# Graph kernel on one core: smaller units of pairs, and one gate product for a whole row

## The chip, the cores and the metric

The kernel runs on one core of one Trainium2 chip. The metric is device time in microseconds (us) of one execution. The five engines that matter are TensorE (PE in the profile, its weight loads PEld), VectorE (DVE), ScalarE (ACT), GpSimd (POOL) and SyncE (SP), which here issues every DMA.

## The reference, cut to what matters

Eight batches of 2048 nodes with 64 channels. `adj` is 8 x 2048 x 2048 in f32. For each batch:

```python
h = relu(layernorm(x))
# layer 0
Ws  = 0.5 * (adj + adj.T)
K   = Ws * sigmoid(U @ U.T)               # gate, the same for all batches
d   = rsqrt(max(K.sum(-1), 1e-12))
x   = x + w_scale * ((K * d[:, None] * d[None, :]) @ h)
h   = relu(layernorm(x))
# layer 1
h   = h @ W;  lh = leaky_relu(h, 0.2)
e   = (lh @ a[:64])[:, None] + (lh @ a[64:])[None, :]
dj  = 0.8 * adj + 0.2 * e
att = softmax(where(dj > 0, dj, -1e12), axis=1)
out = x + relu(att @ h)
```

## The kernel before

All data is f32. A matrix of 2048 x 2048 is cut into 16 tile rows of 128 partitions, and each row into 16 blocks of 128 columns. K is symmetric, so of row r only the blocks r to 15 are made; the blocks to the left of the diagonal are turned over from earlier rows by TensorE.

**Layer 0, row r.** The host lays `adj` and its transpose side by side in units, `pairs`. A unit covers up to UNIT = 8 blocks of one row, so rows 0 to 7 have two units and rows 8 to 15 one: 24 units a batch. SP loads unit n into one of PAIR_SLOTS = 3 buffers of 2048 columns once the sum of unit n-3 is done (`load_pairs_behind`, L224). GpSimd adds the two halves into `k_rows` (`sum_unit`, L311). VectorE multiplies the sum with the gate in place, unit by unit, and sums it along the row into `deg_part` (`k_unit`, L450). TensorE turns blocks of the finished row (L818), ScalarE copies them into `left` and sums them (L615), VectorE adds the partial sums into the degree (`degree`, L461 and L464), GpSimd raises it to the power -0.5 (`invert_degree`, L320; this column is called pow below), ScalarE scales the row's nodes with it (L625), and TensorE multiplies (L839). `k_rows` holds eight rows: row r+8 lies where row r was.

**Layer 1, row j.** A row of the transposed `adj` is loaded into one of four buffers (`adjt`, L235). VectorE adds the source term over 2048 columns (`logits`, L489). ScalarE takes exponentials in four chunks of 512 into PSUM (L699), VectorE masks and sums each chunk (`masked`, L499), forms the total and inverts it (L507, L512), ScalarE scales the row of `hidden` (L710) and TensorE multiplies (L914).

**The order.** Layer 1 of batch b, layer 0 of batch b+1 and the first sums of batch b+2 run in one hand-written order, `step(b)`: a loop over j = 1 to 15. `ROWS_AT` says which layer-0 rows stand at which j (rows 1 and 2 at j=1, 3 and 4 at j=2, and so on to j=9). `SUM_IN` and `SUMS_AHEAD_AT` say after which row or j GpSimd sums which units; `SUMS_AHEAD_END` has the two units that it sums at the end of a step. There GpSimd runs, in this order: the first of them, `lone` (L358, then five dependent halvings L365, whose last releases TensorE's L922), the second, `normalize` of the next batch but one (L349, L351), `add_layer1` (L373), and then the next step's pow of row 0 and its sums. Each engine works its own queue in order. A pow of row r-2 stands in GpSimd's queue ahead of the sums of row r's entry. ScalarE's `scale_row` (L625) stands ahead of exponentials of layer 1 in its queue, so late pows hold those up, and with them VectorE's L499. The sums ahead in j = 8 to 15 exist in steps 0 to 5, layer 0's rows in steps 0 to 6; step 7 is layer 1 alone. Ahead of step 0 a stretch of about 145 us makes the gates, layer 0 of batch 0 and the first sums of batch 1.

Of the kernel before, what the change touches and what calls it, by code (L numbers as in the profile page):

```python
# [18 lines left out]
ALU = mybir.AluOpType  # L19
ACT = mybir.ActivationFunctionType  # L20
AX_X = mybir.AxisListType.X

P = 128
# [76 lines left out]
def gnn_program(nc, x, pairs, adj_t, u_t, consts, out):  # L100
    with ExitStack() as ctx:  # L101
# [19 lines left out]
        deg_part = sb("deg_part", TILES * 6)  # L121
# [34 lines left out]
        s_k = sem("k_units_made")  # L156
# [62 lines left out]
        def _(sp):  # L219
# [30 lines left out]
            def step(b, l0, more):  # L250
# [11 lines left out]
                if more:  # L262
                    load_pairs_behind(b + 2, SUMS_AHEAD_END[:1], False)
                if l0:
                    load_adjt_behind(b, TILES - 1, False)
                if more:
                    load_pairs_behind(b + 2, SUMS_AHEAD_END[1:], False)
# [23 lines left out]
        def _(pool):  # L291
            def sum_unit(b, n):
# [4 lines left out]
                if r >= UNIT:  # L297

                    if r == UNIT:
                        pool.wait_ge(s_filled, work_base(b) + TURN_AT[UNIT])  # L300
                    pool.wait_ge(s_mm0, TILES * b + r - UNIT + 1)
# [116 lines left out]
            for r in range(2, TILES + 2):  # L418
                if r + 1 < UNIT:
                    sum_row(0, r + 1)  # L420
                row(0, r, UNITS_OF[r + 1] if r + 1 in range(UNIT, TILES) else [])
# [12 lines left out]
            sum_unit(1, AHEAD - 1)  # L434
# [5 lines left out]
        def _(dve):  # L440
            def k_unit(b, n):

                r, c0, c1 = UNITS[n]
                dve.wait_ge(s_sum, len(UNITS) * b + n + 1)
                if b == 0:
                    dve.wait_ge(s_drained, GATE_TURNS_BY[r])
                at, w = (c0 - r) * P, (c1 - c0) * P
                col = 6 * r + (1 if r >= UNIT or c0 > r else 0)
                k = k_rows[:, K_AT[r] + at:K_AT[r] + at + w]
                nc.vector.tensor_tensor_reduce(k, k,  # L450
                                               gate[:, GATE_AT[r] + at:GATE_AT[r] + at + w],
                                               0.5, 0.0, ALU.mult, ALU.add,
                                               deg_part[:, col:col + 1]).then_inc(s_k, 1)

            def degree(b, r):
# [3 lines left out]
                dve.wait_ge(s_k, len(UNITS) * b + UNITS_OF[r][-1] + 1)  # L459
# [545 lines left out]
```

## Time and profile before

| | |
|---|---|
| median of 3 runs | 1274.47 us (1273.24 to 1274.99) |
| the profiled execution's own time | 1273.1 us |
| its span, first to last instruction | 1271.3 us |
| DVE busy | 1092.1 us, 86% |
| PE busy | 882.1 us, 69% |
| POOL busy | 843.4 us, 66% |
| ACT busy | 666.1 us, 52% |
| DMA | 286.37 MB, mean 225 GB/s |

The share of an engine is its busy time over the span. An instruction that has started and waits for something inside the machine counts as busy, so a busy share can hold waiting; this matters in this kernel, and is seen when the same form of instruction takes very different times. Each row of the profile's lists of groups gives busy time and the mean duration of one instruction in ns, and then the idle time of the engine just before them with what ended it.

### The profile page before, as it was taken

What the parts mean: (1) busy time and instruction counts of PE and PEld (TensorE: products, weight loads), DVE (VectorE), ACT (ScalarE), POOL (GpSimd) and SP (SyncE); (2) the same over time, 40 slices, a digit from 0 to 9 for tenths busy, and PEclk for the clock granted to TensorE, in tenths of its full rate; (3) what the DMA queues carried; (4) which work ended last, traced back from release to release, by engine and by line L of the source; (5) the groups of instructions that cost most, each with busy time, mean ns of one, the idle gap of its engine ahead of it and who ended that gap; (6) DMA issues with size and microseconds to landing.
All of it is one profiled execution on the core that took longest, in us unless ns stands there. A gap on an engine that the chain in (4) does not pass through costs nothing. (4 is left out here: it accounts for less than half of the span.)

```text
span 1271.3 us, 13677 instructions
## 1 busy us (share of the span) xinstructions
PE 882.1 (69%) x3888; PEld 375.7 (30%) x3888; DVE 1092.1 (86%) x2386; ACT 666.1 (52%) x1546; POOL 843.4 (66%) x454
## 2 busy tenths in 40 slices
PE   7793579565984668745895658856797458947554
PEld 3351234132331324312341323322242123413111
DVE  4623798999989999899989999899998999896994
ACT  5351348543665447644585436654376435755543
POOL 5958776669767687577766797676876777532002
PEclk9896699787996879867997879968798789979677
DMA  6857457755685656774667566866566656443551
GB/s 221 285 180 293 169 214 266 276 206 225 220 321 223 245 209 225 271 269 179 249 261 282 200 228 215 329 225 236 207 245 264 256 192 238 158 165 132 200 184 47
DMA packets 48635, 286.37 MB, mean 225 GB/s; under 512 B 5408, under 2 KB 7584, under 8 KB 21920
## 3 DMA queue, kind: packets, MB, share of 16 engines
q1 hardware_dynamic: 48560, 285.50, 60.9%
q8 instruction: 31, 0.51, 0.2%
q14 instruction: 44, 0.36, 0.1%
HBM read 281.28 MB, written 4.19 MB: 225 GB/s over the span
## 5 line engine op out<-in xcount | busy, mean ns | idle before, releaser
L699 ACT ACTIVATE exps<-adjt,low 128x512 f32<-128x512 f32 x512 | 332.6, 685 | 170.6 <-DVE adjt L499 170.4
L499 DVE SCALAR_TENSOR_TENSOR adjt<-adjt,dst,exps 128x512 f32<-128x512 f32 x512 | 361.3, 743 | 39.8 <-ACT exps L699 37.5
L311 POOL TENSOR_TENSOR k_rows<-pair 128x1024 f32<-128x1024 f32 (+1 forms) x192 | 373.7, 1956 | 25.2 <-PE work L818 18.9
L914 PE MATMUL acc<-adjt,weighed 128*64 128x512 f32 x1024 | 301.5, 721 | 106.1 <-ACT weighed L710 105.6
L489 DVE CUSTOM_DVE_ANT_0 adjt<-adjt,src_row 128x2048 f32<-128x2048 f32 x128 | 341.4, 2667 | 16.9 <-ACT src_row L679 7.6
L320 POOL TENSOR_TENSOR deg_inv<-deg,minus_half 128x1 f32<-128x1 f32 x128 | 201.5, 1576 | 132.8 <-DVE deg L464 132.6
L450 DVE CUSTOM_DVE_ANT_0 k_rows<-k_rows,gate 128x1024 f32<-128x1024 f32 (+1 forms) x192 | 246.4, 1307 | 29.3 <-POOL k_rows L311 24.7
L839 PE MATMUL acc<-k_rows,scaled 128*64 128x512 f32 (+3 forms) x640 | 189.9, 603 | 56.6 <-ACT scaled L625 56.6
L839 PE MATMUL acc<-left,scaled 128*64 128x512 f32 (+3 forms) x576 | 159.3, 541 | 26.7 <-ACT scaled L625 25.5
L615 ACT ACTIVATE left<-work 128x512 f32<-128x512 f32 (+3 forms) x288 | 147.7, 517 | 40.7 <-PE work L818 40.5
L818 PE MATMUL work<-cst,k_rows 128*128 128x128 f32 x960 | 147.5, 288 | 24.3 <-ACT left L615 10.8
L914 PEld LDWEIGHTS acc<-adjt,weighed 128*64 128x64 f32 x1024 | 75.2, 160 | 263.9 <-ACT weighed L710 149.6
L625 ACT ACTIVATE scaled<-x_norm,deg_inv 128x64 f32<-128x64 f32 x128 | 44.4, 347 | 206.8 <-POOL deg_inv L320 188.4
L818 PEld LDWEIGHTS work<-cst,k_rows 128*128 128x128 f32 x960 | 105.6, 144 | 158.1 <-issue 115.1
L358 POOL TENSOR_TENSOR hidden<-hidden,flag 128x1024 f32<-128x1024 f32 x8 | 18.2, 2273 | 146.5 <-ACT weighed L710 146.5
L839 PEld LDWEIGHTS acc<-k_rows,scaled 128*64 128x64 f32 x640 | 63.7, 148 | 97.5 <-ACT scaled L625 59.3
L349 POOL TENSOR_TENSOR ln_var<-ln_var,minus_half 128x16 f32<-128x16 f32 x16 | 58.5, 3655 | 44.8 <-DVE ln_var L480 44.0
L839 PEld LDWEIGHTS acc<-left,scaled 128*64 128x64 f32 x576 | 40.1, 135 | 91.4 <-ACT scaled L625 52.0
L889 PE MATMUL work<-left,cst 128*128 128x512 f32 x64 | 45.2, 871 | 30.4 <-DVE left L518 30.4
L710 ACT ACTIVATE weighed<-hidden,total_inv 128x64 f32<-128x64 f32 x128 | 43.6, 341 | 33.7 <-DVE total_inv L512 29.9
L873 PE MATMUL work<-cst,x_norm 128*128 128x128 f32 x64 | 15.7, 427 | 62.2 <-POOL x_norm L351 62.2
L615 ACT ACTIVATION_READ_ACCUMULATOR left<-work 128x1 f32 x288 | 56.9, 198 | 0.0
(63 smaller groups left out, 807.1 us busy)
## 6 DMA issues: line engine op xcount, KB each, us to landing
adjt<-adj_t SPq DMA_DIRECT2D x128, 1024.0 KB, 5.7
pair<-adj_pairs SPq DMA_DIRECT2D x80, 1024.0 KB, 5.6
pair<-adj_pairs SPq DMA_DIRECT2D x16, 896.0 KB, 4.6
pair<-adj_pairs SPq DMA_DIRECT2D x16, 768.0 KB, 6.5
pair<-adj_pairs SPq DMA_DIRECT2D x16, 640.0 KB, 4.0
pair<-adj_pairs SPq DMA_DIRECT2D x16, 512.0 KB, 3.9
pair<-adj_pairs SPq DMA_DIRECT2D x16, 384.0 KB, 3.6
x_in<-x_rows SPq DMA_DIRECT2D x8, 512.0 KB, 6.7
```

The source lines that it names most:

```text
L311: nc.gpsimd.tensor_tensor(k_rows[:, at:at + w], p[:, 0:w], p[:, w:2 * w], ALU.add).then_inc(s_sum, 1)
L320: nc.gpsimd.tensor_tensor(deg_inv[:, r:r + 1], deg[:, r:r + 1], minus_half[:, r:r + 1], ALU.pow).then_inc(s_deg, 1)
L349: nc.gpsimd.tensor_tensor(ln_var[:, :], ln_var[:, :], minus_half[:, :], ALU.pow).then_inc(s_rstd, 1)
L450: nc.vector.tensor_tensor_reduce(k, k, gate[:, GATE_AT[r] + at:GATE_AT[r] + at + w], 0.5, 0.0, ALU.mult, ALU.add, deg_part[:, col:col + 1] ...
L489: nc.vector.tensor_tensor_reduce(a, a, src_row[:, :], -0.8, 3.0e38, ALU.add, ALU.min, low[:, j:j + 1]).then_inc(s_t, 1)
L499: nc.vector.scalar_tensor_tensor(a, a, dst[:, j:j + 1], exps[:, (q % 2) * CHUNK:(q % 2 + 1) * CHUNK], ALU.is_lt, ALU.mult, part_sum[:, 4 * ...
L615: nc.scalar.activation(left[:, at:at + w], bank(k)[:, 0:w], ACT.Identity, accum_out=deg_part[:, 6 * r + 2 + g:6 * r + 3 + g]).then_inc(s_d ...
L699: nc.scalar.activation(exps[:, (q % 2) * CHUNK:(q % 2 + 1) * CHUNK], adjt[j % ADJT_SLOTS][:, q * CHUNK:(q + 1) * CHUNK], ACT.Exp, bias=low ...
L818: t = pe.transpose(bank(k)[:, (c % 4) * P:(c % 4 + 1) * P], k_rows[:, at:at + P], ident)
L839: m = pe.matmul(acc[:, a - lo:z - lo], lw, rhs, start=(r == 0), stop=(r == TILES - 1 and n == len(parts) - 1))
L889: pe.matmul(bank(W_SRC + k), cst[:, C_SRC + k // 2:C_SRC + k // 2 + 1].to_broadcast([P, P]), left[:, at:at + HALF], start=True, stop=True) ...
L914: m = pe.matmul(chunk_of(acc1, q), weighed[j % 2][:, :], adjt[j % ADJT_SLOTS][:, q * CHUNK:(q + 1) * CHUNK], start=(j == 0), stop=False)
```

## The change

UNIT goes from 8 blocks to 4 and PAIR_SLOTS from 3 to 5. A batch then has 40 units instead of 24, each of at most 512 columns of sum, and the five buffers hold 1024 columns each. The length after which `k_rows` is used again stays eight rows; it now has a name of its own, REUSE. VectorE's product with the gate is made once for a whole row, of up to 2048 columns, and waits for the last unit of the row; `deg_part` needs five columns a row instead of six, and the semaphore of the products counts rows. The lists of the order are written anew in the smaller units. Their blocks stay where they were but for these: of row 5 the blocks 9 to 12 are summed after row 2's pow entry and no longer at the end of the step before, and the last two blocks of row 6 one entry earlier; the two units at the end of a step are now the last four blocks of row 4 (as before) and the first four of row 5 (before: eight).

```diff
-UNIT = 8
+UNIT = 4
+REUSE = TILES // 2
-PAIR_SLOTS = 3
+PAIR_SLOTS = 5
...
-K_IN = {r: [r] if r >= UNIT else [r + 1] if r + 1 < UNIT else [] for r in range(TILES)}
-SUM_IN = {r: UNITS_OF[r + 1] for r in range(UNIT - 1, TILES - 1)} | {2: [11, 12], 3: [13, 14], 4: [15]}
-SUMS_AHEAD_AT = {8: [0], 9: [1], 10: [2], 11: [3], 12: [4], 13: [5, 6], 14: [7], 15: [8]}
-SUMS_AHEAD_END = [9, 10]
+K_IN = {r: [r] if r >= REUSE else [r + 1] if r + 1 < REUSE else [] for r in range(TILES)}
+SUM_IN = {r: UNITS_OF[r + 1] for r in range(REUSE - 1, TILES - 1)} | {2: UNITS_OF[5][1:] + UNITS_OF[6], 3: UNITS_OF[7][:2],
+                                                                       4: UNITS_OF[7][2:]}
+SUMS_AHEAD_AT = {8: UNITS_OF[0][:2], 9: UNITS_OF[0][2:], 10: UNITS_OF[1][:2], 11: UNITS_OF[1][2:], 12: UNITS_OF[2][:2],
+                 13: UNITS_OF[2][2:] + UNITS_OF[3][:2], 14: UNITS_OF[3][2:], 15: UNITS_OF[4][:2]}
+SUMS_AHEAD_END = UNITS_OF[4][2:] + UNITS_OF[5][:1]
...
-            def k_unit(b, n):
-                r, c0, c1 = UNITS[n]
-                dve.wait_ge(s_sum, len(UNITS) * b + n + 1)
+            def k_row(b, r):
+                dve.wait_ge(s_sum, len(UNITS) * b + UNITS_OF[r][-1] + 1)
                 if b == 0:
                     dve.wait_ge(s_drained, GATE_TURNS_BY[r])
...
+                w = (TILES - r) * P
+                k = k_rows[:, K_AT[r]:K_AT[r] + w]
+                nc.vector.tensor_tensor_reduce(k, k, gate[:, GATE_AT[r]:GATE_AT[r] + w], 0.5, 0.0, ALU.mult, ALU.add,
+                                               deg_part[:, 5 * r:5 * r + 1]).then_inc(s_k, 1)
```

## Rows read from the trace of the kernel before

**Rows 1.** The page: span, and each engine's busy time, share and instructions.

```profile
span 1271.3 us, 13677 instructions
...
PE 882.1 (69%) x3888; PEld 375.7 (30%) x3888; DVE 1092.1 (86%) x2386; ACT 666.1 (52%) x1546; POOL 843.4 (66%) x454
```

**Rows 2.** Stretches: length, each engine's busy time (instructions), PEclk, DMA share, GB/s.

```profile
293.00:441.00 148.00, 104.02 (x472) 45.28 (x474) 137.11 (x298) 79.89 (x188) 108.33 (x56) 0.84 0.64 239
...
359.00:368.50 9.50, 9.50 (x58) 4.82 (x56) 6.13 (x20) 7.89 (x24) 4.33 (x3) 1.00 0.68 264
...
368.00:431.00 63.00, 35.91 (x128) 14.61 (x124) 58.85 (x115) 30.98 (x57) 42.38 (x18) 0.78 0.63 237
...
375.00:382.00 7.00, 1.94 (x8) 0.48 (x8) 6.81 (x12) 2.94 (x6) 4.12 (x2) 0.93 1.00 406
```

**Rows 3.** Groups of instructions, forms kept apart, whole span.

```profile
L489 DVE CUSTOM_DVE_ANT_0 adjt<-adjt,src_row 128x2048 f32<-128x2048 f32 x128 | 341.4, 2667 | 16.9 <-ACT src_row L679 7.6 <-issue 4.6 <-DMA adjt<-adj_t 4.3
...
L311 POOL TENSOR_TENSOR k_rows<-pair 128x1024 f32<-128x1024 f32 x80 | 211.6, 2650 | 25.2 <-PE work L818 18.9 <-DMA pair<-adj_pairs 6.2
...
L450 DVE CUSTOM_DVE_ANT_0 k_rows<-k_rows,gate 128x1024 f32<-128x1024 f32 x80 | 146.9, 1843 | 24.3 <-POOL k_rows L311 19.8 <-ACT gate L782 4.5
```

**Rows 4.** Timelines of POOL and DVE, 446 to 453 us: start, duration, instruction.

```profile
446.62 1.90 POOL L351 TENSOR_TENSOR x_norm<-x_norm,ln_var 128x1024 f32<-128x1024 f32 x1
448.48 3.32 POOL L373 TENSOR_TENSOR left<-left,x 128x1024 f32<-128x1024 f32 x1
...
447.31 2.30 DVE L450 CUSTOM_DVE_ANT_0 k_rows<-k_rows,gate 128x1024 f32<-128x1024 f32 x1
...
449.53 2.95 DVE L450 CUSTOM_DVE_ANT_0 k_rows<-k_rows,gate 128x640 f32<-128x640 f32 x1
```

**Rows 5.** Timelines: sums of POOL, products and L489 of DVE that met nothing.

```profile
439.20 2.35 POOL L311 TENSOR_TENSOR k_rows<-pair 128x1024 f32<-128x1024 f32 x1
...
420.96 1.27 POOL L311 TENSOR_TENSOR k_rows<-pair 128x512 f32<-128x512 f32 x1
...
382.36 2.29 DVE L489 CUSTOM_DVE_ANT_0 adjt<-adjt,src_row 128x2048 f32<-128x2048 f32 x1
...
430.73 1.21 DVE L450 CUSTOM_DVE_ANT_0 k_rows<-k_rows,gate 128x1024 f32<-128x1024 f32 x1
...
459.24 0.68 DVE L450 CUSTOM_DVE_ANT_0 k_rows<-k_rows,gate 128x512 f32<-128x512 f32 x1
```

**Rows 6.** Second half of a step: L489's stretch alone, then timelines of POOL and DVE.

```profile
368.00:441.00 73.00, 24.03 (x16) 0.80 0.66 247
...
372.21 4.68 POOL L311 TENSOR_TENSOR k_rows<-pair 128x1024 f32<-128x1024 f32 x2
...
375.15 3.89 DVE L489 CUSTOM_DVE_ANT_0 adjt<-adjt,src_row 128x2048 f32<-128x2048 f32 x1
...
410.53 1.80 DVE L474 TENSOR_SCALAR ln_mean<-ln_mean 128x16 f32<-128x16 f32 x1
```

**Rows 7.** Timelines of POOL, DVE and ACT across the turn of a step.

```profile
431.34 2.36 POOL L358 TENSOR_TENSOR hidden<-hidden,flag 128x1024 f32<-128x1024 f32 x1 [9.12 <-ACT weighed L710]
441.65 4.89 POOL L349 TENSOR_TENSOR ln_var<-ln_var,minus_half 128x16 f32<-128x16 f32 x1
...
440.23 1.34 DVE L480 TENSOR_SCALAR ln_var<-ln_var 128x16 f32<-128x16 f32 x1
...
459.76 0.35 ACT L625 ACTIVATE scaled<-x_norm,deg_inv 128x64 f32<-128x64 f32 x1 [4.59 <-POOL deg_inv L320]
...
461.19 0.75 DVE L499 SCALAR_TENSOR_TENSOR adjt<-adjt,dst,exps 128x512 f32<-128x512 f32 x1 [1.26 <-ACT exps L699]
```

**Rows 8.** Timeline of DVE in the stretch ahead of the steps.

```profile
27.26 3.09 DVE L450 CUSTOM_DVE_ANT_0 k_rows<-k_rows,gate 128x1024 f32<-128x1024 f32 x1 [7.32 <-POOL k_rows L311]
```

**Rows 9.** DMA issues of pairs: KB each, median us from issue to landing.

```profile
pair<-adj_pairs SPq DMA_DIRECT2D x80, 1024.0 KB, 5.6
...
pair<-adj_pairs SPq DMA_DIRECT2D x16, 512.0 KB, 3.9
```

More of the change, by code:

```diff
@@ L120, in gnn_program @@
         weighed = [sb(f"weighed{i}", CH) for i in range(2)]
-        deg_part = sb("deg_part", TILES * 6)
+        deg_part = sb("deg_part", TILES * 5)
         deg = sb("deg", TILES)
@@ L155, in gnn_program @@
         s_sum = sem("pairs_summed")
-        s_k = sem("k_units_made")
+        s_k = sem("k_rows_made")
         s_degp = sem("degrees_summed")
@@ L262, in step @@
                 if more:
-                    load_pairs_behind(b + 2, SUMS_AHEAD_END[:1], False)
+                    load_pairs_behind(b + 2, SUMS_AHEAD_END[:2], False)
                 if l0:
@@ L266, in step @@
                 if more:
-                    load_pairs_behind(b + 2, SUMS_AHEAD_END[1:], False)
+                    load_pairs_behind(b + 2, SUMS_AHEAD_END[2:], False)
                 sp.wait_ge(s_out, b + 1)
@@ L296, in sum_unit @@
                 again = b > 0
[L297 to L301, printed above, removed]
+                if r >= REUSE:
+                    if r == REUSE:
+                        pool.wait_ge(s_filled, work_base(b) + TURN_AT[REUSE])
+                    pool.wait_ge(s_mm0, TILES * b + r - REUSE + 1)
                 elif r == 0 and first and again:
@@ L418, in _ @@
             for r in range(2, TILES + 2):
-                if r + 1 < UNIT:
+                if r + 1 < REUSE:
                     sum_row(0, r + 1)
-                row(0, r, UNITS_OF[r + 1] if r + 1 in range(UNIT, TILES) else [])
+                row(0, r, UNITS_OF[r + 1] if r + 1 in range(REUSE, TILES) else [])
             pool.wait_ge(s_cst, 16)
@@ L433, in _ @@
             normalize(2)
-            sum_unit(1, AHEAD - 1)
+            for n in UNITS_OF[5][:1]:
+                sum_unit(1, n)
             for b in range(BATCH):
@@ L458, in degree @@
                     dve.wait_ge(s_drained, work_base(b) + TURN_AT[r] + TURNS[r])
-                dve.wait_ge(s_k, len(UNITS) * b + UNITS_OF[r][-1] + 1)
-                first = 6 * r + (1 if r >= UNIT else 0)
-                nc.vector.tensor_reduce(deg[:, r:r + 1], deg_part[:, first:6 * r + 2 + TURNS[r]], AX_X,
+                dve.wait_ge(s_k, TILES * b + r + 1)
+                nc.vector.tensor_reduce(deg[:, r:r + 1], deg_part[:, 5 * r:5 * r + 1 + TURNS[r]], AX_X,
                                         ALU.add).then_inc(s_degp, 1)
@@ L467, in make_k @@
                 for r in rows:
-                    for n in UNITS_OF[r]:
-                        k_unit(b, n)
+                    k_row(b, r)
             def mean(n, source):
@@ L615, in left_row @@
                     nc.scalar.activation(left[:, at:at + w], bank(k)[:, 0:w], ACT.Identity,
[L616 removed]
+                                         accum_out=deg_part[:, 5 * r + 1 + g:5 * r + 2 + g]).then_inc(s_drained, 1)
             def scale_row(b, r):
@@ L810, in turn_row @@
             def turn_row(b, r, turns):
-                pe.wait_ge(s_k, len(UNITS) * b + UNITS_OF[r - 1][-1] + 1)
+                pe.wait_ge(s_k, TILES * b + r)
                 for g in range(TURNS[r])[turns]:
```

8 lines of the change are left out of this document (removed).

## The prediction

> **What bounds the kernel now.** I read the page first: VectorE is busy for 86% of the span [rows 1]. Then the stretches. A whole step lasts 148 us, VectorE is busy for 137.11 of them and GpSimd for 108.33 [rows 2], so VectorE sets most of a step. The exception to see is 359 to 368.5 us, rows 12 to 14 of layer 0: TensorE is busy for all of 9.50 us and VectorE for 6.13. What VectorE gains ahead of that stretch is partly waited away in it.
>
> Third, the groups and the timelines, for what VectorE is busy with. Its product of 1024 columns takes 1.21 us when nothing is in its way [rows 5] and 1843 ns in the mean of 80; L489 has a mean of 2667 ns [rows 3], against 2.29 us where it stands alone [rows 5]. The timelines show why [rows 4]. The product that starts at 447.31 ends at 449.61, 1.09 us after GpSimd's L351 ended (448.52); alone it needs 1.21. Then it is GpSimd's turn to wait: L373 should need what the 1024-column sum needs, 2.35 us [rows 5], and takes 3.32, until 451.80. The next product, 640 columns, starts at 449.53 and ends at 452.48, 0.68 us after L373. So an operation of GpSimd and one of these of VectorE never run at once: whichever starts second waits, marked busy, until the first is through, and they take turns. L499, which reads its second operand from PSUM, keeps its 0.75 us [rows 7]. The waiting in the products of 1024 columns is 146.9 - 80 x 1.21 = 50.1 us, that in L489 is 341.4 - 128 x 2.29 = 48.3 us [rows 3, 5]: about 98 us of VectorE's 1092, and other forms come on top.
>
> **The change, part by part.** The sum is made against the span of 1271.3 us; the profiled execution took 1273.1, 1.4 below the median of 1274.47, to which I add the result.
>
> (a) *Smaller sums, second half of a step (j = 8 to 15).* The eight L489 from 368 to 441 us are busy 24.03 us [rows 6]; alone they need 18.3, so 5.7 are waiting. An example: two sums of 1024 run from 372.21 to 376.89, L489 starts at 375.15 and takes 3.89, 1.60 of it behind the second sum [rows 6]. A 16-column operation, L474, takes 1.80 us, which I put at 1.6 us behind a sum. Of these 7.3 us a step, most stand behind sums. A sum of 512 takes 1.27 [rows 5], about half of 2.35. VectorE then waits for the rest of a half piece, takes its turn, and GpSimd's second piece runs under the two L499 that follow (2 x 0.75 us) rather than in front of VectorE. If arrivals fall anywhere in a piece, the wait halves: 3.65 us a step, in the six steps that have sums ahead: -22 us. Bounds: 0, if each arrival again meets nearly a whole piece; -44, if all of these waits go.
>
> (b) *Smaller sums, rows 8 to 15 (j = 4 to 8).* The products wait there too, but the stretch in which TensorE is the slowest follows [rows 2]. From 0 to about -15 us; I take -4.
>
> (c) *The turn of a step (j = 15 to 3).* Here the others wait for GpSimd, from its L358 at 431.34 on. Its chain sets the end: pow of row 0, then ScalarE's L625 at 459.76 after 4.59 us of waiting for a pow, then the exponentials, then VectorE's L499 at 461.19 after 1.26 us idle [rows 7]. What is gained: the unit between `lone` and `normalize` shrinks from 1024 to 512 columns, so L480 (1.34 us at 440.23, of which about 1.1 are behind that sum) is free earlier, and L349, which takes 4.89 us because L489 came just before it, may come ahead of L489 and save about 2: together 3.1 us earlier. What is lost: the 512 columns removed there stand later, ahead of the pow of row 1, with two other blocks; and a whole row's product, 2.2 us instead of 1.21, now comes in front of GpSimd's short dependent halvings. Working the queue on from 430.73 with the durations alone: row 0's product until 432.95, L358 until 434.9, row 1's product until 436.9, the first halving until 438.1, and L489 between the later ones, so `lone` ends near 443.8 instead of 439.2, 4.6 us later. Behind the last halving TensorE's L922 waits, then ScalarE's copy and L373. The pow of row 0 comes at about 454 instead of 452, that of row 1 about 2 us late, and by row 3 the two orders are level again, as VectorE has fewer waits of its own. I take 0 for seven turns, from -3 to +4.6 us a turn.
>
> (d) *More sums.* Two of 512 take 2 x 1.27 - 2.35 = 0.19 us more than one of 1024 [rows 5]. A batch has 16 more: 24 us more of GpSimd over the kernel. In the second half of a step this lies in GpSimd's idle time (42.38 busy of 63 [rows 2]); at the turn three more sums stand on its chain: 7 x 3 x 0.19 = +4 us. Without the cover, +24.
>
> (e) *One product for two.* From 1.21 and 0.68 us for 1024 and 512 columns [rows 5] an instruction's fixed part is 1.21 - 2 x 0.53 = 0.15 us. 64 fewer are 9.6 us of VectorE, all at the turn, where GpSimd's chain leads: I take -2, between 0 and -9.6. The new wait for the last unit of a row holds up what follows in VectorE's queue, but in the steps each row is summed one entry of the order ahead, so I cost it at nothing; were it not, a row would cost up to three sums, 3.8 us.
>
> (f) *The stretch ahead of the steps.* There is no such lead. VectorE idles 7.32 us at 27.26 for the first half of row 1 [rows 8]; it will now wait for the second half too, 2.1 us more, and for rows 1 to 7 a row's product no longer overlaps the second sum. But the products took their turn against the sums anyway (3.09 us for 1.21 in that row). I take +2, from 0 to +6.
>
> (g) *Transfers.* Units of 512 KB land after 3.9 us, of 1024 KB after 5.6 [rows 9]. Five buffers of 1024 columns leave four loads of up to 512 KB ahead of the one in use, as three of 2048 left two of 1024 KB. SP's queue has 16 more issues and waits a batch, each pair load ahead of an `adjt` load as before. GpSimd waited for pairs 6.2 us in all [rows 3]. Cost 0, hidden by GpSimd's idle time; bound +6.
>
> The sum: -22 - 4 + 0 + 4 - 2 + 2 = -22 us. The span becomes 1249, and the median 1274.5 - 22 = 1252.
>
> At (g) a rule speaks against the change. At 375 to 382 us the DMA share is 1.00 with 406 GB/s [rows 2], so there is a moment in which the engines are full. The Trainium skill, "DMA: Bandwidth & Descriptors", section "Measured (HBM→SBUF, 128 partitions, SWDGE, issued from GpSimd)", says to batch transfers to 1 MiB or more to come to three quarters of the peak. By it the pairs would become the slow stream of the second half, rival 4; by the rows the queue holds several transfers at once and the share over that half is 0.64, so the sum stays.
>
> **The rivals.**
>
> 1. *Slower: the whole-row product in front of `lone`.* The 4.6 us of (c) are not made good, because L489 keeps coming between the halvings and L349 is blocked as before. For it: ScalarE and VectorE already idle for GpSimd's pows there [rows 7]. Against it: the same stretch frees L480 and perhaps L349. It gives -22 + 7 x 4.6 = +10 us, 1284; it decides from 3.1 us a turn. The Trainium skill, "SBUF — State Buffer", section "Who interferes with whom", says that the engine that takes the shared port first holds it for the whole instruction; by that the longer product would block GpSimd for all of its 2.2 us.
> 2. *No change.* Arrivals are not spread: the order repeats itself from step to step, and each L489 meets as much of a half piece as it did of a whole one. Residues such as 1.0 us fit in either. (a) is 0: 1274. Against it: the 1.60 us of rows 6 can't occur behind a piece of 1.27.
> 3. *Much faster.* Nearly all waits behind sums go, as half pieces fit under the L499 pairs, and (c) gains its 3 us: -44 - 4, and some turns: about -55, 1220.
> 4. *Transfers become slow.* If a pair lands 1 us late in each of eight j of six steps and nothing covers it, +48 - 22: 1300. With 20 us of idle in 63 on GpSimd, most is covered.
>
> **How the numbers follow.** Forecast (-40 to -5 us) 0.58; rival 3 0.14; rival 2 0.11; rival 1 0.14; rival 4 0.03. Two runs of this kernel tell apart about 0.2%, 2.5 us. Faster is the forecast and rival 3, with a little of rival 2: 0.74; within 0.2% 0.09; slower 0.17. The likeliest case's own range is 1234 to 1269. The range of 8 in 10 takes in half of rival 3 and rivals 2 and part of 1: 1226 to 1280.
>
> **What would show it.** In the profile after, the product and L489 must have less waiting: L489's mean well below 2667 ns, about 2500, and the eight L489 of a second half near 21 us instead of 24.03. `lone`'s last L365 later than now after L358, and the idle before L625 and L499 at the turn tell (c). The sums' total on GpSimd grows. A step should last about 145 us instead of 148. I am wrong if L489's waiting stays, or if VectorE is less busy and idles as much more, waiting for ScalarE's exponentials behind the pows.

## Result, and the profile after

The changed kernel takes 1264.38 us (median of 4 runs, 1262.83 to 1265.6), and the kernel before, run beside it, 1274.73 us (4 runs, 1273.24 to 1275.22). The ratio is 0.992 (95% interval 0.9903 to 0.9937). That is faster by 10.4 us where 22 were forecast: the right direction, and less than half of the size. The profiled execution took 1265.59 us.

The page of after, span and engines, as in [rows 1]:

```profile
span 1263.8 us, 13829 instructions
...
PE 880.7 (70%) x3888; PEld 369.4 (29%) x3888; DVE 1011.5 (80%) x2258; ACT 663.7 (53%) x1546; POOL 897.8 (71%) x582
```

VectorE's busy time fell by 80.7 us (1092.1 to 1011.5) and the span by 7.5. Its idle time, span less busy time, rose from 179.2 to 252.3 us. The work and the waiting at the port were taken off VectorE; most of it came back as idle time. Where, the groups say. First three of before, then those of after:

```profile
L499 DVE SCALAR_TENSOR_TENSOR adjt<-adjt,dst,exps 128x512 f32<-128x512 f32 x512 | 361.3, 743 | 39.8 <-ACT exps L699 37.5
...
L450 DVE CUSTOM_DVE_ANT_0 k_rows<-k_rows,gate 128x1024 f32<-128x1024 f32 (+1 forms) x192 | 246.4, 1307 | 29.3 <-POOL k_rows L311 24.7 <-ACT gate L782 4.5
...
L461 DVE TENSOR_REDUCE deg<-deg_part 128x1 f32<-128x4 f32 (+3 forms) x128 | 19.7, 154 | 36.5 <-ACT left L615 36.5
```

```profile
L314 POOL TENSOR_TENSOR k_rows<-pair 128x512 f32<-128x512 f32 (+1 forms) x320 | 463.5, 1471 | 17.9 <-PE work L816 17.9
...
L497 DVE SCALAR_TENSOR_TENSOR adjt<-adjt,dst,exps 128x512 f32<-128x512 f32 x512 | 361.5, 743 | 61.3 <-ACT exps L697 60.1
...
L487 DVE CUSTOM_DVE_ANT_0 adjt<-adjt,src_row 128x2048 f32<-128x2048 f32 x128 | 336.8, 2632 | 13.8 <-ACT src_row L677 6.3
...
L452 DVE CUSTOM_DVE_ANT_0 k_rows<-k_rows,gate 128x2048 f32<-128x2048 f32 (+15 forms) x128 | 187.9, 1468 | 43.8 <-POOL k_rows L314 43.8
...
L460 DVE TENSOR_REDUCE deg<-deg_part 128x1 f32<-128x3 f32 (+4 forms) x128 | 19.6, 153 | 70.1 <-ACT left L613 70.1
...
pair<-adj_pairs SPq DMA_DIRECT2D x224, 512.0 KB, 4.7
```

L487 is the L489 of before, L497 its L499, L452 the product (L450), L314 the sum (L311), L460 the sum of a degree (L461). L487's mean is 2632 ns instead of 2667 [rows 3]: it hardly moved. Idle for ScalarE's `left` went from 36.5 to 70.1 us, idle for the exponentials from 37.5 to 60.1, and idle for GpSimd's sums from 24.7 to 43.8.

To see where the 7.5 us come from, I cut the span at the starts of L489 (L487), one for each j of each step. The table has four parts of the span in us, summed over the eight steps: ahead of the first one, j = 0 to 4 (the turn), j = 4 to 9 (rows 7 to 15), and j = 9 to the next step's j = 0 (the second half, where sums go ahead). The last column is the rest, from the last L489 on.

```
                ahead   j 0-4    j 4-9   j 9-16 (7 steps + step 7 to j 15)  rest
before          136.6   358.2    324.6   427.1                              24.8
after           134.6   375.3    319.2   408.1                              26.5
difference       -2.0   +17.1     -5.4   -19.0                              +1.8
```

One turn in the middle of the kernel goes from 48.3 to 51.3 us, one second half from 57.2 to 54.3. The loss lies in the turns of steps 1 to 6, those at whose start VectorE makes the products of rows 0 and 1: 2.0 to 3.0 us each. The turn of step 0 is 0.4 us shorter than before, that of step 7 0.6 longer. The whole of step 1, the one that [rows 2] showed with 148.00 us, from one j = 2 to the next; VectorE is busy for 125.32 us instead of 137.11:

```profile
285.00:431.10 146.10, 104.84 (x476) 43.92 (x476) 125.32 (x283) 79.58 (x188) 115.97 (x75) 0.85 0.67 240
```

**The second half.** The eight L487 of a second half alone, as in the first row of [rows 6]:

```profile
364.50:430.50 66.00, 21.93 (x16) 0.79 0.72 268
```

The timelines of POOL and DVE there, with four sums and the L487 that starts among them:

```profile
368.71 7.00 POOL L314 TENSOR_TENSOR k_rows<-pair 128x512 f32<-128x512 f32 x4
...
371.55 3.04 DVE L487 CUSTOM_DVE_ANT_0 adjt<-adjt,src_row 128x2048 f32<-128x2048 f32 x1
```

The eight are busy for 21.93 us (x16 counts the result reads too) in place of 24.03. The L489 that took 3.89 us behind a sum of 1024 columns is an L487 of 3.04 now: 0.75 us of waiting in place of 1.60, as half of a sum is in its way.

**The turn.** The rows are of the turn of step 3, from step 2 to step 3, in both kernels. Before, with L489 of j = 0 at 574.25; first POOL, then DVE:

```profile
579.72 2.60 POOL L358 TENSOR_TENSOR hidden<-hidden,flag 128x1024 f32<-128x1024 f32 x1 [8.74 <-ACT weighed L710]
582.39 4.20 POOL L365 TENSOR_TENSOR hidden<-hidden 128x512 f32<-128x512 f32 x3
586.67 0.32 POOL L365 TENSOR_TENSOR lone_sum<-hidden 128x64 f32<-128x64 f32 x1
...
599.51 1.14 POOL L320 TENSOR_TENSOR deg_inv<-deg,minus_half 128x1 f32<-128x1 f32 x1
...
578.20 1.21 DVE L450 CUSTOM_DVE_ANT_0 k_rows<-k_rows,gate 128x1024 f32<-128x1024 f32 x1
...
579.33 1.22 DVE L450 CUSTOM_DVE_ANT_0 k_rows<-k_rows,gate 128x1024 f32<-128x1024 f32 x1
```

After, with L487 of j = 0 at 564.60; first POOL, then DVE:

```profile
569.16 3.42 POOL L361 TENSOR_TENSOR hidden<-hidden,flag 128x1024 f32<-128x1024 f32 x1 [5.42 <-ACT weighed L708]
572.66 6.33 POOL L368 TENSOR_TENSOR hidden<-hidden 128x512 f32<-128x512 f32 x3
579.07 1.98 POOL L368 TENSOR_TENSOR lone_sum<-hidden 128x64 f32<-128x64 f32 x1
...
591.03 2.61 POOL L323 TENSOR_TENSOR deg_inv<-deg,minus_half 128x1 f32<-128x1 f32 x1
...
568.55 2.27 DVE L452 CUSTOM_DVE_ANT_0 k_rows<-k_rows,gate 128x2048 f32<-128x2048 f32 x1
...
572.12 2.48 DVE L452 CUSTOM_DVE_ANT_0 k_rows<-k_rows,gate 128x1920 f32<-128x1920 f32 x1
...
578.86 2.01 DVE L452 CUSTOM_DVE_ANT_0 k_rows<-k_rows,gate 128x1792 f32<-128x1792 f32 x1
...
588.86 0.15 DVE L460 TENSOR_REDUCE deg<-deg_part 128x1 f32<-128x2 f32 x1 [4.55 <-ACT left L613]
...
589.56 3.66 DVE L487 CUSTOM_DVE_ANT_0 adjt<-adjt,src_row 128x2048 f32<-128x2048 f32 x1 [0.36 <-issue]
...
602.48 0.75 DVE L497 SCALAR_TENSOR_TENSOR adjt<-adjt,dst,exps 128x512 f32<-128x512 f32 x1 [3.79 <-ACT exps L697]
```

Read from L489 of j = 0 on: `lone_sum` ends after 12.74 us before and after 16.45 now. L361 starts 0.61 us into the product of 2048 columns, 3.42 us long, and the three halvings take 6.33 us instead of 4.20, with L487 and a product of 1920 columns between them. The last halving, 0.32 us when free, takes 1.98 behind the product of row 2. The pow of row 0 ends after 29.0 us instead of 26.4, that of row 1 after 36.4 instead of 33.2, and L487 of j = 3 starts after 41.4 instead of 38.4. Between the end of `lone_sum` and that of row 1's pow GpSimd has no gap of more than 0.12 us, in either kernel.

In that gap TensorE is idle too. Its multiplication of `lone_sum`, before (L922) and after (L920), as groups:

```profile
L922 PE MATMUL acc<-uniform,lone_sum 128*64 128x512 f32 x64 | 17.8, 680 | 16.7 <-POOL lone_sum L365 16.7
```

```profile
L920 PE MATMUL acc<-uniform,lone_sum 128*64 128x512 f32 x64 | 25.9, 956 | 38.3 <-POOL lone_sum L368 38.3
```

The four matmuls of this turn, eight records, in the timeline of after:

```profile
581.10 3.68 PE L920 MATMUL acc<-uniform,lone_sum 128*64 128x512 f32 x8 [6.33 <-POOL lone_sum L368]
```

And the stretches in which they stand (columns as in [rows 2]: PEclk is the third figure from the end), of after and then of before:

```profile
581.00:585.00 4.00, 3.68 (x8) 0.77 (x8) 3.27 (x9) 1.20 (x3) 4.00 (x3) 0.50 0.43 123
```

```profile
586.90:589.20 2.30, 1.94 (x8) 0.48 (x8) 2.27 (x2) 1.08 (x2) 2.30 (x2) 1.00 1.02 420
```

After 6.33 us of idle time they run at a granted clock of 0.50, the lower level of 1.2 GHz, and take 3.68 us instead of 1.94. That made TensorE's clock a suspect of its own.

### The profile page after: what moved, and what is told of

It reads as the page before. It is cut to its first block and busy times, and to the rows that moved or that the text cites. A ratio compares the mean times of both kernels' runs of the same rounds, so it can differ in the third digit from the quotient of the medians.

```text
span 1263.8 us, 13829 instructions
## 1 busy us (share of the span) xinstructions
PE 880.7 (70%) x3888; PEld 369.4 (29%) x3888; DVE 1011.5 (80%) x2258; ACT 663.7 (53%) x1546; POOL 897.8 (71%) x582
## 5 line engine op out<-in xcount | busy, mean ns | idle before, releaser
L314 POOL TENSOR_TENSOR k_rows<-pair 128x512 f32<-128x512 f32 (+1 forms) x320 | 463.5, 1471 | 17.9 <-PE work L816 17.9
L497 DVE SCALAR_TENSOR_TENSOR adjt<-adjt,dst,exps 128x512 f32<-128x512 f32 x512 | 361.5, 743 | 61.3 <-ACT exps L697 60.1
L912 PE MATMUL acc<-adjt,weighed 128*64 128x512 f32 x1024 | 305.9, 730 | 101.5 <-ACT weighed L708 101.5
L487 DVE CUSTOM_DVE_ANT_0 adjt<-adjt,src_row 128x2048 f32<-128x2048 f32 x128 | 336.8, 2632 | 13.8 <-ACT src_row L677 6.3
L323 POOL TENSOR_TENSOR deg_inv<-deg,minus_half 128x1 f32<-128x1 f32 x128 | 166.1, 1299 | 110.6 <-DVE deg L463 110.6
L452 DVE CUSTOM_DVE_ANT_0 k_rows<-k_rows,gate 128x2048 f32<-128x2048 f32 (+15 forms) x128 | 187.9, 1468 | 43.8 <-POOL k_rows L314 43.8
L613 ACT ACTIVATE left<-work 128x512 f32<-128x512 f32 (+3 forms) x288 | 147.8, 517 | 35.7 <-PE work L816 35.6
L623 ACT ACTIVATE scaled<-x_norm,deg_inv 128x64 f32<-128x64 f32 x128 | 44.4, 347 | 208.7 <-POOL deg_inv L323 201.6
L361 POOL TENSOR_TENSOR hidden<-hidden,flag 128x1024 f32<-128x1024 f32 x8 | 23.7, 2966 | 128.3 <-ACT weighed L708 128.3
L460 DVE TENSOR_REDUCE deg<-deg_part 128x1 f32<-128x3 f32 (+4 forms) x128 | 19.6, 153 | 70.1 <-ACT left L613 70.1
L613 ACT ACTIVATION_READ_ACCUMULATOR left<-work 128x1 f32 x288 | 57.0, 198 | 0.0
```

Source lines behind the costliest of these rows:

```text
L314: nc.gpsimd.tensor_tensor(k_rows[:, at:at + w], p[:, 0:w], p[:, w:2 * w], ALU.add).then_inc(s_sum, 1)
L323: nc.gpsimd.tensor_tensor(deg_inv[:, r:r + 1], deg[:, r:r + 1], minus_half[:, r:r + 1], ALU.pow).then_inc(s_deg, 1)
L452: nc.vector.tensor_tensor_reduce(k, k, gate[:, GATE_AT[r]:GATE_AT[r] + w], 0.5, 0.0, ALU.mult, ALU.add, deg_part[:, 5 * r:5 * r + 1]).then ...
L487: nc.vector.tensor_tensor_reduce(a, a, src_row[:, :], -0.8, 3.0e38, ALU.add, ALU.min, low[:, j:j + 1]).then_inc(s_t, 1)
L497: nc.vector.scalar_tensor_tensor(a, a, dst[:, j:j + 1], exps[:, (q % 2) * CHUNK:(q % 2 + 1) * CHUNK], ALU.is_lt, ALU.mult, part_sum[:, 4 * ...
L613: nc.scalar.activation(left[:, at:at + w], bank(k)[:, 0:w], ACT.Identity, accum_out=deg_part[:, 5 * r + 1 + g:5 * r + 2 + g]).then_inc(s_d ...
```

## The experiments

"Pieces" are products of VectorE; "sums" are GpSimd's. All kernels were timed in rounds beside the kernel before; the ratio is to it. The table has one line for each, with turns (j = 0 to 4) and second halves (j = 9 to 16) summed as above. These two columns are read from one profiled execution of each kernel, while the executions of one kernel lie up to 9 us apart (before, in one round of eight: 1269.22 to 1278.54). So a difference of 1 to 4 us between two entries is no more than a hint, unless the same difference shows in turn after turn.

```
kernel                          time us  ratio   95% interval      turns  2nd halves
before                                                             358.2  427.1
after                           1264.38  0.9920  0.9903 to 0.9937  375.3  408.1
e1_halves                       1256.14  0.9874  0.9844 to 0.9903  366.5  407.4
e2_row_product_only             1292.68  1.0154  1.0122 to 1.0185  378.8  426.5
e3_row01_halves                 1254.79  0.9835  0.9799 to 0.9871  365.8  407.3
e4_blocks_back                  1269.78  0.9973  0.9955 to 0.9991  372.7  411.3
e5_split_sums_only              1256.83  0.9878  0.9853 to 0.9904  365.0  407.3
e6_busy_tensore                 1346.57  1.0558  1.0524 to 1.0591  442.4  407.6
e7_halves_row1_later            1253.76  0.9824  0.9791 to 0.9858  362.7  408.3
e8_row1_later                   1265.72  0.9928  0.9903 to 0.9952  378.0  405.9
e9_busy_tensore_6               1269.32  0.9962  0.9948 to 0.9976  377.8  409.2
e10_row0_halves                 1256.25  0.9867  0.9849 to 0.9885  367.7  407.7
e11_four_buffers                1258.14  0.9880  0.9858 to 0.9902  367.9  407.4
e12_rows01_halves_row1_later    1254.11  0.9846  0.9825 to 0.9867  362.0  410.6
e13_big_at_turn                 1252.48  0.9827  0.9809 to 0.9845  360.9  407.0
e14_big_at_turn_row1_later      1247.59  0.9795  0.9777 to 0.9812  359.4  405.8
```

### The parts of the change, one by one

**e1_halves.** The changed kernel, with the products of rows 0 to 7 in two pieces again.

```diff
+PIECE = [8 if r < 8 else 16 for r in range(TILES)]
+PIECES = [[(c, min(c + PIECE[r], TILES)) for c in range(r, TILES, PIECE[r])] for r in range(TILES)]
...
+                for i, (c0, c1) in enumerate(PIECES[r]):
+                    last = max(n for n in UNITS_OF[r] if UNITS[n][1] < c1)
+                    dve.wait_ge(s_sum, len(UNITS) * b + last + 1)
...
+                    nc.vector.tensor_tensor_reduce(k, k, gate[:, GATE_AT[r] + at:GATE_AT[r] + at + w], 0.5, 0.0,
+                                                   ALU.mult, ALU.add, deg_part[:, col:col + 1]).then_inc(s_k, 1)
```

> The changed kernel with the products of rows 0 to 7 made in two pieces again (8 blocks and the rest), all else as changed. Theory A: the 3.0 us that each turn of a step (L487 of j=0 to that of j=4) got longer come from the whole-row product of row 1, which takes the port in front of the halvings of lone. Then lone_sum ends about 3.7 us earlier after j=0, the turn falls from 51.3 to about 48.3 us, and the kernel takes about 1264 - 6 x 3 = 1246 us. Theory B: they come from the 768 columns of sums that now stand ahead of row 1's pow. Then the turn stays near 51 us and the time stays within 1262 to 1268.

1256.14 us, 8 faster than the change as it is, and turns of 366.5 us instead of 375.3. The whole-row product costs the change 8.8 us at its turns; the second half doesn't depend on it (407.4 and 408.1). The time lies between the two theories' figures, as the turns stay 8.3 us above before: theory A had taken the whole loss of a turn for the product's.

**e2_row_product_only.** The kernel before, with one product a row and nothing else changed.

```diff
-                    for n in UNITS_OF[r]:
-                        k_unit(b, n)
+                    k_row(b, r)
```

> The kernel before with one product for a whole row, and units of eight blocks in three buffers as before. Theory A: each of seven turns gets about 3 us longer, against one fixed part less per row: 1274 + 17 = about 1290 us. Theory B: the order of the sums is that of before, so the turn stays near 48.3 us or falls by the fixed parts; 1268 to 1275 us.

1292.68 us: slower than the kernel before by 1.5%, as theory A said. With large sums the edit costs 20.6 us in the turns (378.8 against 358.2), 64 fewer instructions and all. The second half is as before (426.5), so the gain there belongs to the sums.

**e4_blocks_back.** The changed kernel, with the blocks of rows 5 and 6 summed where they were before.

```diff
-SUMS_AHEAD_END = UNITS_OF[4][2:] + UNITS_OF[5][:1]
+SUMS_AHEAD_END = UNITS_OF[4][2:] + UNITS_OF[5][:2]
```

> The changed kernel with the blocks of rows 5 and 6 summed where they were before: eight blocks of row 5 at the end of a step, two fewer of row 6 ahead of row 1's pow. Theory A: little changes; lone ends where it did, normalize comes 1.2 us later and the pow of row 1 earlier; 1262 to 1267 us, turn near 51. Theory B: the turn falls to about 48.3 us and the time to about 1247.

1269.78 us (1265.07 to 1273.22, 10 runs): 5 us slower than the change, and the intervals of the two ratios don't meet. In the traces the turns are 2.6 us shorter and the second halves 3.2 longer. So moving the blocks is not what the change loses by. Beside whole products it seems to gain some 5 us, beside products in pieces nothing (1256.14 us in e1, 1256.83 in e5). Neither theory had that, and why the time is spread over 8 us is not known.

**e5_split_sums_only.** Both undone: products in two pieces, blocks where they were. What is left of the change is the smaller sums.

```diff
 UNIT = 4
+PIECE = [8 if r < 8 else 16 for r in range(TILES)]
-SUMS_AHEAD_END = UNITS_OF[4][2:] + UNITS_OF[5][:1]
+SUMS_AHEAD_END = UNITS_OF[4][2:] + UNITS_OF[5][:2]
```

> Both undone: sums of at most 512 columns in five buffers, products in two pieces and the blocks of rows 5 and 6 where they were. This is the kernel before with the sums split alone. Either theory: the turn is near 48.3 us, or up to 0.6 us more for three more sums of 0.19 us each, and the second half of a step keeps its gain of 3 us (L487 of j=9 to that of j=16 about 54.3 instead of 57.2): about 1274 - 2 - 5 - 19 = 1248 us. If the time is near 1264, the split of the sums itself costs what the turn lost.

1256.83 us. Second halves 407.3 against 427.1, so all of that gain is theirs; and 6.8 us are lost in the turns, 365.0 against 358.2, with no whole-row product in them. 1248 us was expected.

With e2 and e4 this makes a table of four, all with the blocks where they were (large sums in three buffers, small ones in five); turns in us:

```
                 products in two pieces    whole-row products
large sums       358.2 (before)            378.8 (e2)
small sums       365.0 (e5)                372.7 (e4)
```

The two parts don't add up. Small sums cost the turns 6.8 us beside products in pieces, and save 6.1 beside whole ones; the whole-row product costs 20.6 us beside large sums, and 7.7 beside small ones (8.8 with the blocks moved). So a share of the 17.1 us can be given to each part only for a stated order: sums first 6.8, then blocks 1.5 (e1 against e5), then products 8.8.

**e11_four_buffers.** e1 with four buffers for five.

```diff
-PAIR_SLOTS = 5
+PAIR_SLOTS = 4
```

> Small sums, products in two pieces, and four buffers of pairs instead of five. If the gain of the second half of a step (57.2 to 54.3 us from j=9 to j=16) is of the smaller sums at the port, it stays with four buffers: 1255 to 1259 us. If it is of sums that can be made earlier because more loads are under way, it shrinks toward 57 us, and the time grows to 1262 or more.

1258.14 us. The second halves are the same (407.4), so the gain there is one of the size of a sum, not of the number of buffers. Ahead of the steps its trace is 3.6 us longer (138.8 against 135.2). That isn't the buffers as such: e14 below has four and needs 134.8.

### Which product, and is it TensorE's clock?

**e3_row01_halves.** Rows 0 and 1 alone in two pieces, the rest whole.

```diff
+PIECE = [8 if r < 2 else 16 for r in range(TILES)]
```

> The changed kernel with the products of rows 0 and 1 alone in two pieces, those of rows 2 to 7 whole. If the loss at the turn comes from the two products next to lone, this is as fast as with all in two pieces (1256 us, turn 49.4 us). If the whole products of rows 2 and 3, which come behind the first L487 and in front of normalize and the pows, cost as much, it stays nearer 1264 than 1256.

1254.79 us, turns of 365.8: as good as all eight rows in pieces.

**e10_row0_halves.** Row 0 alone.

```diff
+PIECE = [8 if r < 1 else 16 for r in range(TILES)]
```

> The changed kernel with the product of row 0 alone in two pieces. If L361 is what is held up (it waited 1.5 us for row 0's whole product, and each thing behind it meets the next product), this gives most of the 9 us: 1255 to 1259 us. If row 1's product in front of the halvings costs by itself, lone_sum still ends about 2 us late and the time is 1260 to 1265.

1256.25 us, turns of 367.7: 7.6 of the 8.8 us of e1 come from the product of row 0 alone, one more instruction a batch. The trace shows how `lone` is freed. POOL and then DVE, with L493 of j = 0 at 562.41:

```profile
567.88 2.59 POOL L364 TENSOR_TENSOR hidden<-hidden,flag 128x1024 f32<-128x1024 f32 x1 [6.29 <-ACT weighed L714]
570.55 4.40 POOL L371 TENSOR_TENSOR hidden<-hidden 128x512 f32<-128x512 f32 x3
575.03 0.33 POOL L371 TENSOR_TENSOR lone_sum<-hidden 128x64 f32<-128x64 f32 x1
...
566.36 1.21 DVE L458 CUSTOM_DVE_ANT_0 k_rows<-k_rows,gate 128x1024 f32<-128x1024 f32 x1
...
567.50 1.22 DVE L458 CUSTOM_DVE_ANT_0 k_rows<-k_rows,gate 128x1024 f32<-128x1024 f32 x1
...
570.85 2.99 DVE L458 CUSTOM_DVE_ANT_0 k_rows<-k_rows,gate 128x1920 f32<-128x1920 f32 x1
```

`lone_sum` ends after 12.95 us, 12.74 before, though row 1's product is whole and comes in among the halvings. The waiting there has moved to VectorE (2.99 us for 1920 columns). The 3.5 us that `lone_sum` gains are worth 1.2 us in this turn (51.3 to 50.1).

**e8_row1_later** and **e7_halves_row1_later.** The product of row 1 is moved behind the first L487 of a step, in the changed kernel and in e1.

```diff
-                if more:
-                    make_k(b + 2, [1])
...
+                    if l0 and j == 1:
+                        make_k(b + 1, [1])
```

> The changed kernel, whole-row products, with that of row 1 behind the first L487 instead of ahead of it. Theory A: the row 1 product in front of the halvings is what costs; with it gone from there this is at least as good as two pieces: 1248 to 1257 us. Rival: it only moves the block of 2 us from the halvings to normalize, and the time stays at 1262 to 1266 us.

> Products in two pieces, small sums, and the product of row 1 made behind the first L487 of the step instead of ahead of it, so that nothing of layer 0 takes the port between L358 and the first halvings. Theory A: lone_sum ends about 2 us earlier after j=0 than with two pieces alone, the turn falls from 49.4 to 47 or 48 us: about 1242 to 1250 us. Rival: L487 comes earlier by as much and takes the port instead, so lone ends no earlier, and the later product delays row 2: 1254 to 1262 us.

With whole products nothing is gained (1265.72 us, turns 378.0), as the rival said: row 0's product still stands in front of L361. With pieces `lone_sum` ends after 10.9 to 11.2 us instead of 12.5 to 13.3 in five of six turns, near what theory A said, but the turns fall only from 366.5 to 362.7, and 1253.76 us is 2.4 us less than e1's median, taken on another chip. Theory A's 1242 to 1250 us were missed.

**e12_rows01_halves_row1_later.** e3 and the later product together.

```diff
+PIECE = [8 if r < 2 else 16 for r in range(TILES)]
...
+                        make_k(b + 1, [1])
```

> What the runs point to: small sums, products of rows 0 and 1 in two pieces and of the others whole, and row 1's product behind the first L487. From 1254.8 (rows 0 and 1 in two pieces) and 1253.8 (all in two pieces, row 1 later), if the two add up: 1251 to 1253 us. If not, 1254 to 1257.

1254.11 us. It doesn't go beyond e3 (1254.79) or e7 (1253.76): the turns fall to 362.0 and the second halves rise to 410.6.

**e6_busy_tensore.** The changed kernel with 20 more matmuls a turn in front of L920, whose results nothing reads, so that TensorE isn't idle there.

```diff
+                for i in range(20):
+                    pe.matmul(acc0[:, (i % 2) * CHUNK:(i % 2 + 1) * CHUNK], ident, gate[:, 0:CHUNK],
+                              start=True, stop=True)
                 gather_lone(b)
```

> The changed kernel with 20 added matmuls of 512 columns on TensorE at each turn, between the last L912 and L920, into the accumulator of layer 0, which nobody reads then; they lie in TensorE's wait of 6.3 us for lone_sum. Theory C: part of the loss at the turn is TensorE's clock, granted 0.50 when L920 comes so late, where it was 1.00 before. Then L920 falls from 3.68 to about 1.94 us and L861 from 1.97 to 1.09, the turn falls by up to 2.6 us, and the time to 1246 to 1254 us. Rival: L920's end is not on the path, as GpSimd's pow of row 0 waits for its own sums and normalize anyway: 1262 to 1267 us.

1346.57 us. The 20 matmuls are too many: at one turn they took 17.43 us, 0.87 each, and now it is they that L920 waits for. So the run says nothing of the clock.

**e9_busy_tensore_6.** The same with six.

```diff
+                for i in range(6):
```

> The changed kernel with 6 added matmuls of 512 columns on TensorE at each turn, between the last L912 and L920. The 20 of the run before took 17.4 us, three times what I had reckoned, and were themselves what the others waited for; 6 take 5.2 us and fit into the wait of 6.3. Theory C (the clock is part of the loss): L920 is near 1.94 us instead of 3.68, row 1's L613 comes 2.6 us earlier, so L487 of j=2 starts before L376 and no longer holds the pow of row 0 up; the turn falls from 51.3 to about 49 us and the time to about 1250. Rival: L376 waits for L354 as before, and what the clock gives is waited away: 1262 to 1267 us.

The added matmuls (L948) and L920 at the turn of step 4, then L920's group:

```profile
722.14 5.42 PE L948 MATMUL acc<-gate,cst 128*128 128x512 f32 x12
728.55 1.94 PE L920 MATMUL acc<-uniform,lone_sum 128*64 128x512 f32 x8 [0.99 <-POOL lone_sum L368]
```

```profile
L920 PE MATMUL acc<-uniform,lone_sum 128*64 128x512 f32 x64 | 15.5, 605 | 4.0 <-POOL lone_sum L368 4.0
```

L920 is back at 1.94 us, and idle time before it is down from 38.3 to 4.0 us in all. The time is 1269.32 us, 5 more than the change; in the traces 3.8 of that is the turn of step 7, which rose from 27.1 to 30.9. The turns of steps 1 to 6, with the end of `lone_sum` counted from L487 of j = 0 and L920's duration, all read from the timelines (us):

```
step                    1      2      3      4      5      6
after  lone_sum ends    16.45  13.14  16.45  16.45  16.45  16.45
       L920 takes       3.68   1.94   3.68   3.68   3.68   3.68
       turn             51.3   50.3   51.3   51.3   51.3   51.3
e9     lone_sum ends    16.45  16.45  13.14  16.46  12.89  16.45
       L920 takes       1.94   1.94   1.94   1.94   1.94   1.94
       turn             51.3   51.3   50.3   51.3   50.1   51.3
```

In steps 1, 4 and 6 the two differ only from L920 on, which ends 1.7 us earlier in e9, and L487 of j = 2, which starts earlier with it (22.2 instead of 24.6 us in step 4). The turn is 51.3 us all the same. So the lower clock is something that the late `lone_sum` brings with it, and costs the turn nothing. The turns that are shorter, in both kernels, are those in which `lone_sum` ended early, and they are shorter by 1.0 to 1.2 us only. In e10, where it ends after 12.7 us in three turns, these are 1.6 us shorter than 51.3. So of the 3 us that a turn lost, at most about half hangs on the late `lone_sum`.

### The other half of the turn's loss

By then 6.8 us of the turns' 17.1 were open: those that e5 shows with small sums alone. In e5 the L489 of j = 2 comes in just before the pow of row 0, which waits for it: POOL, then DVE, from L489 of j = 0 at 562.25:

```profile
585.74 2.92 POOL L380 TENSOR_TENSOR left<-left,x 128x1024 f32<-128x1024 f32 x1
588.61 2.60 POOL L327 TENSOR_TENSOR deg_inv<-deg,minus_half 128x1 f32<-128x1 f32 x1
...
587.01 3.79 DVE L495 CUSTOM_DVE_ANT_0 adjt<-adjt,src_row 128x2048 f32<-128x2048 f32 x1
```

**e13_big_at_turn.** e5, with units of eight blocks in rows 4 to 7 (summed at the turn), of four in all others.

```diff
-UNITS = [(r, c, min(c + UNIT, TILES)) for r in range(TILES) for c in range(r, TILES, UNIT)]
-PAIR_SLOTS = 5
+UNIT_OF = [8 if r in (4, 5, 6, 7) else 4 for r in range(TILES)]
+UNITS = [(r, c, min(c + UNIT_OF[r], TILES)) for r in range(TILES) for c in range(r, TILES, UNIT_OF[r])]
+PAIR_SLOTS = 4
...
-        pair = [sb(f"pair{i}", 2 * UNIT * P) for i in range(PAIR_SLOTS)]
+        pair = [sb(f"pair{i}", 2 * (8 if i % 2 == 0 else 4) * P) for i in range(PAIR_SLOTS)]
```

> Products in two pieces and blocks where they were, with sums of 512 columns in rows 0 to 3 and 8 to 15, but sums of up to 1024 columns again in rows 4 to 7, which are the rows summed at the turn of a step and in its first three j. The units lie in four buffers of 2048, 1024, 2048 and 1024 columns. Theory S (the split sums at the turn cost it about 1 us each time, because an L489 gets in between two pieces and then a pow waits for it): the turn comes back from 49.2 to about 48.3 us, the second half stays at 54.3, span about 1247, time about 1249. Rival T (the turn's 0.9 us comes from elsewhere, such as the earlier start of the first L489 relative to GpSimd's chain, when the second half is shorter): the turn stays at 49.2, time about 1256 as with all sums split.

Turns of 360.9 us, against 365.0 with small sums and 358.2 before: 4.1 of the 6.8 us come back, and the second halves stay at 407.0. It has four buffers instead of five, but e11 shows no shorter turns for that. The same rows, from L489 of j = 0 at 565.11:

```profile
587.25 3.32 POOL L381 TENSOR_TENSOR left<-left,x 128x1024 f32<-128x1024 f32 x1
590.53 1.14 POOL L328 TENSOR_TENSOR deg_inv<-deg,minus_half 128x1 f32<-128x1 f32 x1
...
591.81 2.97 DVE L496 CUSTOM_DVE_ANT_0 adjt<-adjt,src_row 128x2048 f32<-128x2048 f32 x1
```

The pow is ahead of L496 now: it ends after 26.56 us, in e5 after 28.96, before after 26.4. By the pow of row 1 most of that is made up in e5 (33.89 us against 33.22 before), and the turn is 0.8 us longer. In e1 the pow of row 0 is on time (25.33), and with it the order of before; the five sums behind it take 8.84 us and the turn is 49.6 us. So with the moved blocks as much is lost though L489 and the pow keep their order, and the order is not shown to be the cause. The rest of e13 is told by `lone_sum`: in the turns of steps 1 and 6 it ends after 12.46 us, as before, and they take 48.3 us, as before; in the four others it ends 0.3 to 0.8 us later, and they take 0.3 to 0.8 us longer. The median is 1252.48 us, not the 1249 expected: the stretch ahead of the steps is 3.9 us longer than e5's in the traces (139.3 and 135.4).

**e14_big_at_turn_row1_later.** e13 with the later product of row 1.

```diff
+                    if l0 and j == 1:
+                        make_k(b + 1, [1])
```

> As the kernel with large sums at the turn and products in two pieces, and the product of row 1 behind the first L489 of a step. Row 1's later product took 0.5 to 0.7 us off a turn when the sums were split. Theory S: the two add up, the turn is about 47.7, span about 1243, time about 1245. Rival T: 48.7 a turn as with split sums, time about 1253.

1247.59 us, the fastest of all: 2% under the kernel before (0.9795, 0.9777 to 0.9812), and 17 us under the change. Against e13 its span is 7.2 us shorter (1244.1 and 1251.3): 1.5 us in the turns, which go between 47.7 and 49.2 us, 1.2 in the second halves, and 4.4 in the stretch ahead of the steps (134.8 against 139.3). The edit moves nothing in that stretch, and the profiled execution was e13's slowest and e14's fastest, so those 4.4 us can't be put down to it. By the medians e14 gains 4.9 us on e13.

## Why the prediction was right in direction and wrong in size

By its own terms, against the parts of the span:

- **(a) Smaller sums, second half: held.** -22 forecast, -19.0 measured, and e5 gives it to the sums alone. The reason held too: the wait of 1.60 us became 0.75. The eight L487 were put near 21 us and are 21.93. But L487's mean, put at about 2500 ns, is 2632: what its instructions lost in the second halves (161.4 to 148.9 us busy, all steps) they took back in the turns (88.2 to 95.2).
- **(b) Rows 8 to 15: held.** -4 forecast, -5.4 measured.
- **(c) The turn: failed.** 0 forecast; with (d) and (e) +2, measured +17.1. The hand-made queue was right as far as `lone` in five of the six turns: 4.6 us later forecast, 3.7 measured at the turn shown, and the pow of row 0 2.6 later where 2 was forecast. What failed is the sentence that follows, that by row 3 the two orders are level again, as VectorE has fewer waits of its own. VectorE did have fewer, and they were no use, as it wasn't the engine waited for. GpSimd runs from `lone` to the pow of row 1 without a gap, and made up nothing of its delay there: row 1's pow ended 3.2 us later. The exponentials stand behind that pow in ScalarE's queue, VectorE stood idle for them (3.79 us), and L487 of j = 3 came 3.0 us later. VectorE's other idle time there, 4.55 us for L613's copy, is not on this path: in e9 L487 of j = 2 came 2.4 us earlier (step 4) and the turn kept its 51.3 us. The whole-row product in front of `lone` is rival 1's mechanism, priced at 4.6 us a turn. Beside small sums the product was worth 8.8 us in all, 1.5 in each of six turns (e1); the rest of the 17.1 came with the small sums and the moved blocks. The Trainium skill, "SBUF — State Buffer", section "Who interferes with whom", calls the shared port pair an exclusive lock; the trace agrees with it (L361, 3.42 us, ends 1.76 us after the product of 2.27 us that it started under).
- **(d) More sums: too small, by another way than thought.** +4 forecast from the fixed part of an instruction; e5 shows 6.8 in the turns, beside products in pieces. 4.1 of it is undone by large sums there (e13). e5's trace shows an order turned round, an L489 ahead of a pow, and not the fixed part; that this is the cause is argued only, and e1, with the moved blocks, loses as much a turn without it.
- **(e) One product for two: -2 forecast.** No gain can be seen: in e2, where nothing else is changed, the turns are 20.6 us longer. What the fewer instructions gave is in that sum and can't be told apart.
- **(f) Ahead of the steps: can't be judged.** +2 forecast, -2.0 measured. Over all kernels this stretch lies between 132.9 and 139.3 us, and e13 and e14, which have the same instructions up to there, are 4.4 us apart.
- **(g) Transfers: held.** Pairs of 512 KB landed after 4.7 us, and GpSimd waited for none (17.9 us idle before L314, all of it TensorE). The stream is as fast as it was, 240 GB/s in step 1 and 239 before. By the rule of the Trainium skill, "DMA: Bandwidth & Descriptors", section "Measured (HBM→SBUF, 128 partitions, SWDGE, issued from GpSimd)", to batch to 1 MiB or more, as the prediction read it, rival 4 would have come; the trace shows nothing of it.

The rest behind the last L487 is 1.8 us longer, which is L920's 3.63 us instead of 1.94, unforecast. The prediction had also named what would show it wrong: VectorE less busy and idle for as much more, waiting for the exponentials behind the pows. That came: 80.7 us less busy, 73.1 more idle, 22.6 of it for the exponentials and 33.6 for ScalarE's `left`. The sum of misses is +15.1 (turns), +3.0 (a), -1.4 (b), -4.0 (f), +1.8: 14.5 us, which is -22 against -7.5 in the profiled spans.

**What stays open.** How much of the small sums' loss at the turns is the order of L489 and the pow: no kernel moved that L489 alone. Why small sums save 6.1 us beside whole products and cost 6.8 beside pieces. And what sets the 0.9 us by which `lone` starts later in some turns than in others.

## What to carry to other kernels

Where two engines share a port in turns, the size of an instruction says how long the other may have to wait: make it small where the other engine sets the time, and judge each place by itself, as small sums gave 20 us in one part of the step here and, beside products in pieces, cost 7 in another. To merge two instructions of an engine with slack saves nothing if the longer one falls in front of a chain of short dependent ones; cutting one product a batch in two gave 8 us. And a delay worked out is not made good by "fewer waits" of an engine that is itself waiting: name what it would be idle for before writing 0. Of two edits at the same place, test each with and without the other: here their costs didn't add up.

## What the runs showed of the hardware

- The end of an instruction is a door for the other engine. Two products of 1024 columns, back to back, let L364 in between them: in e1 it starts under the first and takes 2.36 us, and the second product takes 2.92 instead of 1.21. One product of 2048 columns made the same instruction (L361) take 3.42. POOL, then DVE, of e1:

```profile
567.46 2.36 POOL L364 TENSOR_TENSOR hidden<-hidden,flag 128x1024 f32<-128x1024 f32 x1 [4.42 <-ACT weighed L714]
...
566.85 1.21 DVE L458 CUSTOM_DVE_ANT_0 k_rows<-k_rows,gate 128x1024 f32<-128x1024 f32 x1
...
567.98 2.92 DVE L458 CUSTOM_DVE_ANT_0 k_rows<-k_rows,gate 128x1024 f32<-128x1024 f32 x1
```

- A pow of one column, 0.54 us of work where nothing is in its way (368.20 us of after), takes 2.60 us in e5 and 2.61 in the change if it starts while L489 runs, and ScalarE's L623 waits for it.
- One f32 matmul of 512 columns shows as two records. How long it takes at the full clock differs with its shape: the six of e9, with 128 columns of weights, took 5.42 us, 0.90 each; the four of L920, with 64, took 1.94, 0.49 each.
